# Keeping the softmax in the query banks and choosing experts by sorting, in a fused attention and expert kernel

### Which function is being tuned?

```python
xn = _layernorm(x, axis=-1)
# attention, for each token and head over 7 neighbours
scores = jnp.einsum('bhsd,bhskd->bhsk', q, k_win) * SCALE
scores = jnp.where(valid[None, None], scores, -jnp.inf)
attn = jax.nn.softmax(scores, axis=-1)
out = jnp.einsum('bhsk,bhskd->bhsd', attn, v_win)
# experts
top_gates, top_idx = jax.lax.top_k(xf @ Wg.T + bg, 2)
top_gates = jax.nn.softmax(top_gates, axis=-1)
h = jax.nn.gelu(jnp.einsum('nd,erd->enr', xf, W1), approximate=False)
eout = SCALING * jnp.einsum('enr,edr->ned', h, W2)
x = x + out @ w_o + b_o + sum(top_gates * eout[top_idx])
```

### What was edited?

- The scores lie in the query bank in the order (window, token, head) in place of (token, window, head), as the products do in `prod`. The exponentials are written over the scores, the probabilities over the exponentials, and `weighted` reads them from the bank. `sc` is gone.
- The probabilities are computed by VectorE in all groups; before, GpSimd did it in groups 1 to 7.
- The query copies of the next group (`q_in`) wait for `weighted` of the same half instead of the exponentials, and stand later in the stream of ScalarE.
- The eight statistics instructions of group t+4 stand one by one between the steps of `softmax` (for t = 1, 2, 3); before, they stood together behind it.
- `choose` sorts the 8 logits of each token with `max`, looks up their places with `max_index`, and compares the first two places with the experts' numbers. The places of groups 2 and up go to an unused part of query bank 0. The exponential is of one difference for each token instead of eight, and `weigh` on GpSimd makes both gates from it.

```diff
@@ choose
                 dve.wait_ge(s_qkv_sb, projected(n, GROUP - 1))
+                for j in range(GROUP):
+                    last = nc.vector.max(g_sorted[:, j, :], logit[n % 2][:, j, :])
+                last.then_inc(s_sorted, 1)
                 if past(n, 1):
                     dve.wait_ge(s_gexp, n)
-                done(nc.vector.tensor_reduce(g_top[:, 0, :], logit[n % 2][:], AX, ALU.max))
-                done(nc.vector.tensor_tensor(by_token(g_dif[:]), logit[n % 2][:], each(0), ALU.subtract))
+                dve.wait_ge(s_sorted, n + 1)
+                g_place = g_place_psum if n >= 2 else g_place_sb
+                for j in range(GROUP):
+                    last = nc.vector.max_index(g_place[:, j, :], g_sorted[:, j, :], logit[n % 2][:, j, :])
+                last.then_inc(s_top, 1)
+                nc.vector.tensor_tensor(g_dif[:], g_sorted[:, :, 1], g_sorted[:, :, 0], ALU.subtract).then_inc(s_top, 1)
                 if past(n, 1):
                     dve.wait_ge(s_gate, n)
-                done(nc.vector.scalar_tensor_tensor(g_tmp[:], g_dif[:], 0.0, tie, ALU.is_equal, ALU.mult))
-                done(nc.vector.tensor_reduce(g_top[:, 1, :], by_token(g_tmp[:]), AX, ALU.max))
-                done(nc.vector.tensor_tensor(by_token(g_sel1[:]), by_token(g_tmp[:]), each(1), ALU.is_equal))
-                done(nc.vector.scalar_tensor_tensor(g_sel2[:], g_sel1[:], TAKEN, g_dif[:], ALU.mult, ALU.add))
-                done(nc.vector.tensor_reduce(g_top[:, 2, :], by_token(g_sel2[:]), AX, ALU.max))
-                done(nc.vector.tensor_tensor(by_token(g_tmp[:]), by_token(g_sel2[:]), each(2), ALU.is_equal))
-                done(nc.vector.tensor_tensor(g_tmp[:], g_tmp[:], tie, ALU.mult))
-                done(nc.vector.tensor_reduce(g_top[:, 3, :], by_token(g_tmp[:]), AX, ALU.max))
-                done(nc.vector.tensor_tensor(by_token(g_sel2[:]), by_token(g_tmp[:]), each(3), ALU.is_equal))
-                nc.vector.tensor_tensor(g_sel1[:], g_sel1[:], g_sel2[:], ALU.add).then_inc(s_top, 1)
+                dve.wait_ge(s_top, TOP_STEPS * n + 1)
+                for k, sel in enumerate((g_sel1, g_sel2)):
+                    nc.vector.tensor_tensor(by_token(sel[:]), by_token(expert),
+                                            spread(g_place[:, 0, k:k + 1], [EXPERTS, GROUP], [0, EXPERTS]),
+                                            ALU.is_equal).then_inc(s_top, 1)
@@ weigh (GpSimd)
                 pool.wait_ge(s_gexp, n + 1)
+                op(g_first[:], g_exp[:], minus_one, ALU.subtract)
+                op(g_first[:], g_first[:], minus_one, ALU.pow)
+                op(g_second[:], g_exp[:], g_first[:], ALU.mult)
                 pool.wait_ge(s_top, TOP_STEPS * (n + 1))
-                op(g_w[:], g_exp[:], g_sel1[:], ALU.mult)
-                op(four, weight[:, :, 0:4], weight[:, :, 4:8], ALU.add)
-                op(four[:, :, 0:2], four[:, :, 0:2], four[:, :, 2:4], ALU.add)
-                op(g_sum[:], four[:, :, 0], four[:, :, 1], ALU.add)
-                op(g_sum[:], g_sum[:], minus_one, ALU.pow)
+                for sel, weight in ((g_sel1, g_first), (g_sel2, g_second)):
+                    op(by_token(sel[:]), by_token(sel[:]), spread(weight[:, 0:1], [1, GROUP], [0, EXPERTS]), ALU.mult)
...
@@ q_in, exponentials (ScalarE)
-                    act.wait_ge(s_exp, 2 * (t - 1) + h + 1)
+                    act.wait_ge(s_pv, 2 * (t - 1) + h + 1)
+                    if h == 0:
+                        act.wait_ge(s_top, TOP_STEPS * min(t + 2, GROUPS))
...
-                if past(t, 1):
-                    act.wait_ge(s_pv, 2 * t + h - 1)
-                act.activation(spread(sc[h][:, 0, 0:1], [HEADS * WINDOW, HALF], [1, WINDOW], [WINDOW, HEADS]),
-                               spread(qbank[h][:, 0:1], [WH, HALF], [HEADS, WINDOW], [1, HEADS]),
-                               ACT.Exp, scale=SCALE).then_inc(s_exp, 1)
+                s = qbank[h][:, 0:HALF * WH]
+                act.activation(s, s, ACT.Exp, scale=SCALE).then_inc(s_exp, 1)
@@ body (ScalarE)
-                if active(t + 1):
-                    for h in range(2):
-                        q_in(t + 1, h)
                 if active(t + 3):
                     normalise(t + 3)
                 if active(t + 1):
-                    hidden(t + 1, range(0, 6))
+                    hidden(t + 1, range(0, 3))
+                    q_in(t + 1, 0)
+                    hidden(t + 1, range(3, 6))
                 attention_in(t, 0)
                 if active(t + 1):
                     hidden(t + 1, (6, 7))
+                    q_in(t + 1, 1)
@@ products (VectorE)
                 nc.vector.tensor_tensor(
-                    spread(prod[h][:, 0, 0:1], [DIM, WINDOW], [WINDOW * DIM, HALF], [1, DIM]),
-                    spread(qbank[h][:, 0:1], [0, WINDOW], [DIM, HALF], [1, DIM]),
-                    spread(windows(K0, slot), [DIM, WINDOW], [DIM, HALF], [1, DIM]),
+                    prod[h][:], spread(qbank[h][:, 0:1], [0, WINDOW], [1, HD]), windows(K0, slot),
                     ALU.mult).then_inc(s_qk, 1)
@@ weighted
-                        spread(sc[h][:, first * HEADS, 0:1],
-                               [1, WINDOW], [WINDOW, pairs], [0, HEAD_DIM]),
+                        spread(qbank[h][:, first * HEADS:first * HEADS + 1],
+                               [HW, WINDOW], [1, pairs], [0, HEAD_DIM]),
@@ softmax, probabilities
             def softmax(t):
+                n = t + 4 if t > 0 else GROUPS
                 scores_left(t)
+                one_statistic(n, 0)
                 for h in range(2):
                     maximum(t, h)
+                    one_statistic(n, 2 * h + 1)
                     less_maximum(t, h)
-                for h in range(2):
-                    total(t, h)
-                    inverse(t, h)
+                    one_statistic(n, 2 * h + 2)
+                total(t, 0)
+                one_statistic(n, 5)
+                inverse(t, 0)
+                one_statistic(n, 6)
+                total(t, 1)
+                probabilities(t, 0)
+                inverse(t, 1)
+                one_statistic(n, 7)
+                probabilities(t, 1)
+
+            def probabilities(t, h):
+                dve.wait_ge(s_rec, 2 * t + h + 1)
+                s = qbank[h][:, 0:HALF * WH].rearrange("p (k n) -> p k n", n=HW)
+                nc.vector.tensor_tensor(s, s, spread(srec[h][:, 0:1], [0, WINDOW], [1, HW]), ALU.mult)\
+                    .then_inc(s_prob, 1)
...
```

More of the change, by code:

```diff
@@ L44 @@
 C_IDENT = 0
-C_TIE = C_IDENT + P
-C_EDGE = C_TIE + GW
+C_EXPERT = C_IDENT + P
+C_EDGE = C_EXPERT + GW
 C_NORM = C_EDGE + 2
@@ L51 @@
 NEVER = -1e30
-TAKEN = -3e38
 W_ALL = 3 * DIM + EXPERTS
@@ L61 @@
 VAR_STEPS = 5
-TOP_STEPS = 12
+TOP_STEPS = 4
 GATE_STEPS = 5
@@ L68, in constants @@
     c[:, C_IDENT:C_IDENT + P] = np.eye(P)
-    c[:, C_TIE:C_TIE + GW] = np.tile(np.arange(EXPERTS, 0, -1), GROUP)
+    c[:, C_EXPERT:C_EXPERT + GW] = np.tile(np.arange(EXPERTS), GROUP)
     c[0::PARTS, C_EDGE] = NEVER
@@ L136, in attention_and_experts @@
         prod = [sb(f"prod{h}", [P, WINDOW, HD]) for h in range(2)]
-        sc = [sb(f"sc{h}", [P, HW, WINDOW]) for h in range(2)]
         smax = [sb(f"smax{h}", [P, HW]) for h in range(2)]
@@ L149, in attention_and_experts @@
         logit = [sb(f"logit{b}", [P, GROUP, EXPERTS]) for b in range(2)]
-        g_top = sb("g_top", [P, 4, GROUP])
-        g_dif = sb("g_dif", [P, GW])
-        g_tmp = sb("g_tmp", [P, GW])
+        g_sorted = sb("g_sorted", [P, GROUP, EXPERTS])
+        g_place_sb = sb("g_place", [P, GROUP, EXPERTS], mybir.dt.uint32)
+        g_dif = sb("g_dif", [P, GROUP])
         g_sel1 = sb("g_sel1", [P, GW])
         g_sel2 = sb("g_sel2", [P, GW])
[L155 to L158, removed]
+        g_exp = sb("g_exp", [P, GROUP])
+        g_first = sb("g_first", [P, GROUP])
+        g_second = sb("g_second", [P, GROUP])
         gates = sb("gates", [P, P])
@@ L189, in attention_and_experts @@
         rounds = [front[0], front[1], chain[1]]
+        g_place_psum = qbank[0][:, HALF * WH:HD].bitcast(mybir.dt.uint32).rearrange("p (j e) -> p j e", e=EXPERTS)
         ybank = [pb("ybank0"), pb("ybank1")]
@@ L200, in attention_and_experts @@
         ident = const_sb[:, C_IDENT:C_IDENT + P]
-        tie = const_sb[:, C_TIE:C_TIE + GW]
+        expert = const_sb[:, C_EXPERT:C_EXPERT + GW]
         edge = [const_sb[:, C_EDGE:C_EDGE + 1], const_sb[:, C_EDGE + 1:C_EDGE + 2]]
@@ L244, in attention_and_experts @@
         s_qkv_sb = sem("s_qkv_sb")
+        s_sorted = sem("s_sorted")
         s_top = sem("s_top")
@@ L432, in by_token @@
                     return spread(a, [EXPERTS, GROUP], [1, EXPERTS])
-                four, weight = g_tree[:], by_token(g_w[:])
                 pool.wait_ge(s_gexp, n + 1)
+                op(g_first[:], g_exp[:], minus_one, ALU.subtract)
+                op(g_first[:], g_first[:], minus_one, ALU.pow)
```

(68 more changed lines are left out.)

### Where does the old version spend its time?

The page is one execution under the profiler, slowest core; times in us unless marked ns, Lnnn a source line. Parts: engine busy times, 40 slices in busy tenths (PEclk is TensorE's granted clock), DMA queues, the critical chain, the costliest instruction groups (busy, mean ns, idle before and its releaser), DMA issues.

```text
span 277.3 us, 5000 instructions
## 1 busy us (share of the span) xinstructions
PE 254.1 (92%) x1826; PEld 232.9 (84%) x1826; DVE 258.8 (93%) x379; ACT 173.9 (63%) x441; POOL 192.9 (70%) x188
## 2 busy tenths in 40 slices
PE   3987978798999899999999999999999999999685
PEld 3575867688999789978998899978998999889585
DVE  4979989999999999999999999999999999899992
ACT  1499986794469676796479565976576544643200
POOL 2634219947897999759985999739956798759500
PEclk9999999999999999999999999999999999999979
DMA  7655384002902850276005900393027600590102
GB/s 229 196 152 152 97 202 88 0 0 76 224 14 83 199 106 0 80 177 128 0 26 158 204 2 0 110 199 78 1 83 177 126 2 32 154 197 5 76 0 76
DMA packets 13398, 27.12 MB, mean 98 GB/s; under 512 B 1079, under 2 KB 2750, under 8 KB 13374
## 3 DMA queue, kind: packets, MB, share of 16 engines
q1 hardware_dynamic: 12940, 26.15, 37.3%
q10 hardware_dynamic: 434, 0.65, 0.7%
HBM read 22.34 MB, written 4.46 MB: 97 GB/s over the span
## 4 chain that ended last, share of the span: by engine, by line
DVE 48%; PE 25%; ACT 11%; issue 7%; POOL 6%; DMA 1%; DVEq 0%; POOLq 0%
DVE prod L870 11%; DVE prod L935 10%; PE chain L1187 9%; DVE qbank L879 8%; PE front L1155 5%; PE ybank L1131 4%; POOL hid L463 3%; ACT xn L523 2%; ACT sc L606 2%; ACT KV L568 2%; PE chain L1155 2%; DVE qbank L915 2%; DVE smax L909 2%; DVE x_lo L805 1%; POOL g_sum L428 1%
## 5 line engine op out<-in xcount | busy, mean ns | idle before, releaser
L463 POOL TENSOR_TENSOR hid<-hid,spread_gates 128x512 f32<-128x512 f32 x64 | 84.3, 1351 | 14.4 <-DMA spread_gates<-gates_dram 10.3
L935 DVE TENSOR_TENSOR prod<-sc,KV 128x3584 f32<-128x3584 f32 (+1 forms) x22 | 63.7, 2919 | 0.9 <-POOL sc L452 0.9
L870 DVE TENSOR_TENSOR prod<-qbank,KV 128x3584 f32<-128x3584 f32 x16 | 62.1, 3886 | 1.1 <-PE chain L1187 1.0
L1131 PEld LDWEIGHTS ybank<-w_sb,hid 128*128 128x128 f32 x512 | 59.7, 192 | 0.7
L1131 PE MATMUL ybank<-w_sb,hid 128*128 128x128 f32 x512 | 59.7, 275 | 0.0
L1187 PE MATMUL chain<-const_sb,prod 128*128 128x128 f32 x448 | 53.4, 278 | 4.4 <-DVE prod L935 3.6
L1187 PEld LDWEIGHTS chain<-const_sb,prod 128*128 128x128 f32 x448 | 51.0, 144 | 6.7 <-DVE prod L935 4.0
L614 ACT ACTIVATE oT_sb<-chain 128x512 f32<-128x512 f32 x16 | 9.6, 599 | 39.2 <-PE chain L1187 39.2
L452 POOL TENSOR_TENSOR sc<-sc,srec 128x448 f32<-128x448 f32 x14 | 25.1, 1794 | 11.6 <-DVE srec L927 11.6
L879 DVE TENSOR_REDUCE qbank<-prod 128x448 f32<-128x3584 f32 x8 | 31.1, 3894 | 0.2
L584 ACT ACTIVATE hid<-front 128x512 f32<-128x512 f32 x48 | 27.7, 597 | 4.9 <-PE front L1155 2.2
(11 more groups left out here) (151 smaller groups left out, 508.9 us busy)
## 6 DMA issues: line engine op xcount, KB each, us to landing
spread_gates<-gates_dram SPq DMA_DIRECT2D x32, 512.0 KB, 9.2
X<-in_x_dram SPq DMA_DIRECT2D x7, 512.0 KB, 3.5
out_dram<-X SPq DMA_DIRECT2D x7, 512.0 KB, 2.8
X<-in_x_dram SPq DMA_DIRECT2D x2, 256.0 KB, 3.9
out_dram<-X SPq DMA_DIRECT2D x2, 256.0 KB, 2.0
prod<-in_x_dram SPq DMA_DIRECT2D x2, 168.0 KB, 4.8
prod<-in_w_dram ACTq DMA_DIRECT2D x1, 256.0 KB, 5.5
w_sb<-in_w_dram SPq DMA_DIRECT2D x1, 256.0 KB, 4.4
```

The source lines that it names most:

```text
L463: nc.gpsimd.tensor_tensor(hid[:, i, :], hid[:, i, :], spread_gates[:, m, h * HD:(h + 1) * HD], ALU.mult).then_inc(s_hidg, 1)
L870: nc.vector.tensor_tensor(spread(prod[h][:, 0, 0:1], [DIM, WINDOW], [WINDOW * DIM, HALF], [1, DIM]), spread(qbank[h][:, 0:1], [0, WINDOW], ...
L935: last = nc.vector.tensor_tensor(spread(prod[h][:, 0, first * DIM:first * DIM + 1], [HD, WINDOW], [HEAD_DIM, pairs], [1, HEAD_DIM]), sprea ...
L1131: last = nc.tensor.matmul(ybank[h][:, j * DIM:(j + 1) * DIM], hid[:, h * CHUNKS + m, j * P:(j + 1) * P], w2_sb[:, m, :], start=False, stop ...
```

### How long did it take before?

| | |
|---|---|
| time, median of 3 | 280.11 us |
| profiled execution | 279.07 us, span 277.3 us |
| TensorE busy (matmuls) | 254.1 us, 92% |
| VectorE busy | 258.8 us, 93% |
| ScalarE busy | 173.9 us, 63% |
| GpSimd busy | 192.9 us, 70% |
| chain that ended last | VectorE 48%, TensorE 25%, ScalarE 11%, issue 7%, GpSimd 6% |
| granted clock of TensorE | 0.994 of full speed, mean |

### Did it help?

Change in run time: -1.5%.

The changed kernel takes 275.67 us, the median of 4 runs (274.62 to 276.51), against 279.96 us of the kernel before beside it: a ratio of 0.9852, 95% interval 0.9812 to 0.9892. It is faster by 4.3 us; the profiled execution took 275.66 us, with a span of 273.8 us, 3.5 us less than before.

What follows compares the result with a forecast made beforehand. VectorE, 93% busy, was taken to bound the loop over groups, with TensorE at 92%. Terms of +8.0 - 0.9 - 5.8 - 1.8 = -0.5 us, and +0.3 us for the query copies, gave 279.9 us, range 276.3 to 284.0.

Steps and rivals of the forecast that it cites:

- the one on the query copies: Query copies waiting for the weighted products push ScalarE's transposed copies back: perhaps 0.5 us in some groups, +0.3 us in all.
- close behind: TensorE, 92% busy, is close behind VectorE, so a shorter VectorE can't bring its whole saving; no size given.
- The sum on VectorE: Probabilities, GpSimd wait, choice and statistics: +8.0 - 0.9 - 5.8 - 1.8 = -0.5 us.
- the wait for GpSimd: GpSimd's removed work was off the path; only VectorE's 0.9 us of waiting for it comes back.
- The choice: On VectorE, from 2.96 us to 2.0 to 2.5 us each: 4 to 7.5 us back over eight, -5.8 summed.
- The probabilities: Two products of 448 elements added to VectorE in seven groups: about 1.15 us a group, +8.0 us in all.
- The statistics: Put into about six gaps between dependent VectorE steps, hiding 0.1 us each, in three groups: -1.8 us.

### Why was the prediction wrong?

It forecast 279.9 us with a range from 276.3 to 284.0 us; measured were 275.67 us.

**The main cause.** Two engines had rounds of almost the same length for a group of tokens, and the change shortened both. VectorE's round of group 3 went from 30.40 to 29.97 us, mostly by a choice 0.65 us shorter; the probabilities that it took over and the statistics placed in gaps nearly cancel in it (0.19 us more). TensorE's round went from 30.41 to 29.97 us: ScalarE's copies of the next queries now stand behind its first GELUs, so that the tenth matmul of the hidden layer no longer waits for a GELU (0.24 us behind the ninth instead of 0.57). In the kernel before, the new choice alone gave 277.47 us (from 279.49), the new order of the copies alone 278.64 us (from 279.79), and both together 275.97 us, which is the whole change within the intervals. In the four full rounds of their traces they gave 0.4, 0.9 and 2.6 us. In whole times the two alone add up to 3.2 us against 3.8 us together, which the intervals do not tell apart; that each needs the other rests on the traces, where the tenth matmul still comes 0.56 us behind the ninth with the choice alone, 0.50 us with the order alone, and 0.23 us with both.

**The step that failed** is the one on the query copies: that they would push ScalarE's other copies back and cost VectorE 0.3 us. Moved alone, in the kernel before, they saved 1.2 us. The step looked at what the copies would now be ahead of and not at what they had stood in front of. TensorE was called close behind, a limit to what VectorE's saving could bring, and this limit was taken as fixed. It was not: TensorE's stage for the hidden layer took 4.74 us in the round of group 3, a wait for GELU included, and 4.30 us after. With the new choice and the copies at their old place the kernel before took 277.47 us, inside the range; the whole change with the copies at their old place was not run. What the step feared shows once: VectorE waits 0.63 us instead of 0.19 us for ScalarE's `x_hi` copies in the round of group 4.

**The sum on VectorE was off too.** Its terms were +8.0 us for the probabilities, -5.8 for the choice, -1.8 for the statistics and -0.9 for the wait for GpSimd, -0.5 in all. Measured were +6.3, -5.2, -2.1 and -0.9, and another -2.4 us of hold-ups that no term had: -4.3 us, of which longer waits for TensorE and ScalarE took back 1.7. So on VectorE alone the sum was 3.8 us too high. How the miss of 4.2 us divides between this and the step on the copies stays open: each engine's gain shows only as far as the other's allows, and no run parts them.

**The choice** was right: 2.0 to 2.5 us were forecast for one, 2.31 measured, which takes 5.2 us off VectorE over eight, against 5.8 in the sum. That TensorE would take part of it was right too: with the old choice put back into the changed kernel it took 278.53 us, 3 us more and not 5.2.

**The probabilities** were put too high, at 1.15 us a group and 8.0 us in all, and cost 0.9 us a group, 6.3 us. In groups without statistics, where their order also fills a gap between two dependent steps, 0.82 to 0.97 us was measured.

**The statistics**, put into gaps between dependent steps, were sized at 1.8 us on VectorE; 2.1 us was measured there, but with all eight behind the softmax again they lengthened the four full rounds by only 1.0 us and left the time at 276.43 us, whose interval overlaps that of the change.

**Not seen: hold-ups.** The sum took back 0.9 us of waiting for GpSimd. Others were recorded as work, and no term of the sum had them. One step of GpSimd in the kernel before, on its timeline:

```profile
207.77 4.50 POOL L452 TENSOR_TENSOR sc<-sc,srec 128x448 f32<-128x448 f32 x1 [0.32 <-DVE srec L927]
```

VectorE beside it, on its own timeline:

```profile
207.61 3.83 DVE L935 TENSOR_TENSOR prod<-sc,KV 128x3584 f32<-128x3584 f32 x1
211.35 0.20 DVE L834 TENSOR_REDUCE g_top<-logit 128x8 f32<-128x64 f32 x1
211.59 0.76 DVE L835 TENSOR_TENSOR g_dif<-logit,g_top 128x64 f32<-128x64 f32 x1
```

GpSimd's product of 0.97 us when alone lasts 4.50 us, as a weighted product of two SBUF tensors (207.61 to 211.44) holds it off. Then VectorE's difference (L835) takes 0.76 us instead of 0.22 and ends only after GpSimd is done (212.27). This stood twice in the trace before, and a weighted product stretched from 3.88 to 4.42 us once: 1.6 us, gone after. The Trainium skill, "SBUF — State Buffer", section "SBUF: two separate sides", has this as an exclusive lock between a GpSimd instruction that reads SBUF and a VectorE one with two SBUF inputs. By that rule reading the probabilities from PSUM should end it, and the traces agree: a step of GpSimd inside a weighted product takes 0.21 us in the changed kernel, and 2.79 us where the products read the probabilities from SBUF. In time it bought nothing measurable here once GpSimd had no probabilities: 275.41 us with SBUF, 275.67 us with the bank.

**Not seen: one more hold-up at the end.** The weighted products of the last group are in eight parts. Their mean is 1179 ns before and 1081 ns after, as if each had become shorter. It is one of them alone. GpSimd's last scaling of probabilities before, then the first three of VectorE's eight parts:

```profile
262.24 1.78 POOL L452 TENSOR_TENSOR sc<-sc,srec 128x448 f32<-128x448 f32 x1 [0.17 <-DVE srec L927]
```

```profile
262.10 1.09 DVE L935 TENSOR_TENSOR prod<-sc,KV 128x896 f32<-128x896 f32 x1
263.11 1.86 DVE L935 TENSOR_TENSOR prod<-sc,KV 128x896 f32<-128x896 f32 x1
264.90 1.08 DVE L935 TENSOR_TENSOR prod<-sc,KV 128x896 f32<-128x896 f32 x1
```

After, in the groups of instructions of VectorE:

```profile
L908 DVE TENSOR_TENSOR prod<-qbank,KV 128x896 f32<-128x896 f32 x8 | 8.1, 1081 | 0.0
```

The first part delays GpSimd, whose step of 0.97 us ends at 264.02, and that delays the second part by 0.8 us; the other seven take 1.08 or 1.09 us, as all eight do after. This 0.8 us makes the hold-ups 2.4 us in all and pays for most of what the probabilities add in the last group (0.97 us). The new order of the scores has no part in it, as the undisturbed parts take the same in the old order as in the new. The kernels with only the new choice, only the new order of copies, or both still have GpSimd's step there, and all show one part of 1.86 us and seven of 1.08 or 1.09.

### What carries over to other kernels?

When two engines have rounds of the same length, a change to one shows only part of its worth (here a choice that takes 5.2 us off VectorE brought 2.0 us); read for both what would end each round if the other were free, and try the two remedies together. An engine that is 92% busy over the kernel is not at its floor because it shows few waits: look at the start-to-start spacing of like instructions, where 0.57 us among 0.24 us gave the wait away. Such a wait does not name its cause, as it stood there too when VectorE set the pace (0.50 us). When an operation is moved in an engine's stream, ask first whom it had kept waiting at the old place.

### What did the runs show of the hardware?

- Sorting and looking up are cheap on VectorE: eight sorts of 8 values in 0.64 us, and 0.14 us for a load and a look-up, recorded with 75 and 160 to 170 ns. The Trainium skill, "Perfetto Trace Analysis", section "Optimizing Scalar/DVE Operations", says that recorded latencies of small steps are about twice the time the engine is taken; the trace agrees, with sorts recorded at 153 ns and 0.07 us apart.
- A mean hides a hold-up: eight equal products of 896 elements had a mean of 1.18 us, and it was seven of 1.08 or 1.09 us and one of 1.86 us. The order (token, head, window) or (window, token, head) made no difference to them, nor to those with 3584 elements (3.88 us in both).
- GpSimd's hold-up passes back: one weighted product on VectorE kept a step of GpSimd for 3.5 us, and that step then kept VectorE for 0.54 us. It is booked as busy time of both and as no wait of either.
